# Second attention: row maxima computed half a batch further ahead, and the gated projection added to x on VectorE

## The chip, the cores and the metric

One core of one Trainium2 chip runs the whole program in one launch. The metric is the device time of an execution in microseconds (us). TensorE, VectorE, ScalarE, GpSimd and SyncE each run a queue of their own in order and meet only at semaphores. In the profile they are PE (PEld for its weight loads), DVE, ACT, POOL and SP.

## The reference

Two transformer blocks with adaptive layer norm act on x, which is 32 batches of 256 tokens by 128 features in float32. In both blocks

```
h = layernorm(x) * (1 + ca) + sa
x = x + ga * attention(h)
h = layernorm(x) * (1 + cb) + sb
x = x + gb * mixture_of_experts(h)
```

with ga and gb given per batch by a small product. Only the second block's attention is touched by the change:

```
q, k, v = split(h @ w_attn)              # 16 heads of 8 features
att = q k^T * 8 ** -0.5, causal mask
y = softmax(att) v, heads side by side
x = x + ga * (y @ w_proj)
```

The softmax needs the maximum of each row of att, since nothing bounds the scores here. In the first block the scores are capped by a tanh, and its attention takes no maxima.

## The kernel before, in words

The program has stages one behind the other: the first attention over 32 batches, the first routing and expert stage in 71 tiles of 256 rows, the second attention over 32 batches, the second expert stage in 71 tiles, and a last sum. The change lies in the second attention (`l == 1`).

**The pipeline.** Each engine has a function `step(b, stage)` with its order written out by hand. `steps` (L281) calls it for k = -4 to 38, and `stage(n, work)` does `work` for batch b+n if that batch exists. So a step of batch b holds the scores of b, the preparation of batches ahead and the finishing of those behind. Nothing but the order in these lists and the semaphores decides when something runs.

**Ahead of the scores.** GpSimd gathers the expert outputs of batch b+4 with four indirect transfers (`gather_y`, L546), ScalarE scales them with the gates (`gate_y`, L694), and GpSimd adds them to x (`combine_y`, L556). VectorE takes the layer norms' statistics and their inverse roots by a chain of small instructions (`step_roots`, L1303, with three rounds of Newton's method in `rsqrt`) for the front of batch b+3 and the back of batch b-2 at once, and normalizes. TensorE transposes h (`transposed_h`), ScalarE copies it (`copy_h`), TensorE multiplies it with w_attn (`qkv_products`), and ScalarE copies q and k to slots of 16 columns per head (`copy_slots`, L666). One column of a slot is a 1 in k and carries minus the row's maximum in q, so that the product gives the score less its maximum.

**The maxima.** q and k of batch b+1 are transposed (`transposed_q`, `transposed_k`) and copied (ScalarE `copy_qa`, L682; VectorE `copy_k`, L1368, which writes four copies of k with rows masked out). Then TensorE computes all scores of the batch in six groups to PSUM banks 2 and 3, adds the causal mask with one more product each (L982), and VectorE reduces each group to its maxima (`maxima`, L1376), 1024 columns at a time. Every group needs the banks free, so it waits for the reduction of the group before it (`max_done`). After the sixth, q is transposed again with the maxima in it (`transposed_qm`, L986), and ScalarE copies it (`copy_qm`, L688).

**The scores.** TensorE computes them for the second time, transposed, in six groups to PSUM banks 0 and 1. ScalarE takes the exponential of each group (`exponential`, L709), GpSimd clears what the causal mask forbids (`mask`, L527), and TensorE multiplies with v (`values`, L1006 and L1008). `four_groups(b, c, m)` (L941) issues score group c of batch b and maxima group m of batch b+1 interleaved, on different rows of the array. Both kinds of group come in the shapes 0, 1 and 2, the last with twice as many matmuls of half the width. A step's six score groups are paired as (0, none), (1, 0), (2, 1), (3, 2), (4, 3), (5, 4), and the maxima group 5 runs alone at the end of the step.

**Behind the scores.** The output is normalized, transposed, projected and multiplied by the gate on VectorE (`back_residual`, L1404). GpSimd adds it to x (`residual`, L530). Then follow the second layer norm (`back_norm`, GpSimd `back`), the router's product (`router_logits`), the ranking of experts on VectorE for each pair of batches (`compare`, `count`, `choose`, `pick`, `place_rows`), and the scatter of the rows to their expert's region by four indirect transfers of GpSimd per batch (`scatter_h`, L568, seven batches behind).

The functions that the diff touches, and what calls them:

## Time and profile before

| | us |
|---|---|
| median of 3 runs | 2183.91 |
| lowest and highest | 2170.39, 2185.13 |
| profiled execution | 2178.59 |
| its span | 2176.5 |

| engine | busy us | share of the span |
|---|---|---|
| PE | 1702.1 | 78% |
| DVE | 1278.3 | 59% |
| POOL | 1088.1 | 50% |
| ACT | 1056.3 | 49% |

Shares are means over stages with different limits, so they say little of the second attention by themselves. It runs from the first gather at 920.8 us to the first loads of the last expert stage at some 1765 us. The mean granted clock of TensorE over the span is 0.916 of 2.4 GHz.

### The profile page before, as it was taken

The page shows a single profiled execution, that of the slowest core. Times are in us where ns is not written, and L with a number is a line of the kernel's source. Part 1 is how long each engine was busy: PE and PEld are TensorE (multiplying, and loading weights), DVE is VectorE, ACT ScalarE, POOL GpSimd, SP SyncE. Part 2 cuts the span into 40 slices and gives each one's busy share as a digit, 9 for nine tenths or more (in the row PEclk, how much of TensorE's full clock was granted, in tenths as well). Part 3 has the DMA queues.
Part 4 walks back from the last instruction along what each step waited for, and adds up shares of the span by engine and source line. Part 5 has one row for each costly group of instructions (what it writes and reads, how often), then busy time and mean ns, then how long its engine had stood idle before and what let it go on. Part 6 is the DMA issues. An engine that isn't in the chain of part 4 may idle for free. (4 is left out here: it accounts for less than half of the span.)

```text
span 2176.5 us, 47757 instructions
## 1 busy us (share of the span) xinstructions
PE 1702.1 (78%) x16481; PEld 1220.0 (56%) x16481; DVE 1278.3 (59%) x3638; ACT 1056.3 (49%) x1771; POOL 1088.1 (50%) x1392
## 2 busy tenths in 40 slices
PE   5888888872678999748888888888888549999990
PEld 2444444441368888625555555555555338888880
DVE  6888888877911221135677777777776513333337
ACT  3999999991712222114444444444443113333336
POOL 2555555551054444234657777777765523344430
PEclk7999999995589999959999999999999569999995
DMA  1011110101056666510001111111110166666657
GB/s 51 21 36 36 36 34 29 36 26 31 0 163 183 187 185 181 134 29 15 23 26 36 35 36 36 38 37 34 38 30 26 39 165 199 198 199 197 203 177 232
DMA packets 135125, 185.88 MB, mean 85 GB/s; under 512 B 17899, under 2 KB 108015, under 8 KB 134944
## 3 DMA queue, kind: packets, MB, share of 16 engines
q1 hardware_dynamic: 116576, 148.32, 22.1%
q0 software_dynamic: 17280, 34.64, 6.7%
q8 instruction: 110, 1.80, 0.4%
q10 hardware_dynamic: 1088, 0.53, 0.2%
q14 instruction: 71, 0.58, 0.1%
HBM read 146.49 MB, written 37.85 MB: 85 GB/s over the span
## 5 line engine op out<-in xcount | busy, mean ns | idle before, releaser
L527 POOL TENSOR_SCALAR_AFFINE_SELECT probs_all<-probs_all 128x512 f32<-128x512 f32 (+1 forms) x384 | 316.7, 832 | 378.2 <-ACT probs_all L715 220.6
L1179 PE MATMUL ps<-xT,probs_all 128*128 128x256 f32 x1136 | 283.9, 393 | 40.5 <-DMA probs_all<-exp 27.1
L718 ACT ACTIVATE probs_all<-ps 128x1024 f32<-128x1024 f32 x192 | 196.5, 1023 | 225.7 <-PE ps L962 123.4
L643 POOL DMA_INDIRECT y_dram<-yo,ids x142 | 139.4, 982 | 228.9 <-issue 196.9
L1179 PEld LDWEIGHTS ps<-xT,probs_all 128*128 128x128 f32 x1136 | 207.6, 193 | 82.2 <-issue 33.5
L1653 DVE COPY xT<-ps 128x256 f32<-128x256 f32 x142 | 60.3, 424 | 316.2 <-PE ps L1167 316.2
L1203 PE MATMUL ps<-probs_all,tanh 128*128 128x128 f32 x1704 | 213.5, 275 | 1.8 <-DVE yo L1674 1.2
L1203 PEld LDWEIGHTS ps<-probs_all,tanh 128*128 128x128 f32 x1704 | 207.0, 192 | 6.0 <-issue 1.5
L1382 DVE TENSOR_REDUCE QKx<-ps 128x4 f32<-128x1024 f32 x128 | 156.8, 1225 | 79.0 <-PE ps L982 77.9
L715 ACT ACTIVATE probs_all<-tanh 128x1024 f32<-128x1024 f32 x192 | 199.1, 1077 | 0.0
L962 PE MATMUL ps<-QT,KT_all 32*128 32x256 f32 x1024 | 152.3, 413 | 59.2 <-ACT probs_all L718 31.6
L706 ACT ACTIVATE tanh<-ps 128x1024 f32<-128x1024 f32 x192 | 188.5, 1055 | 6.6 <-PE ps L913 6.6
L816 ACT ACTIVATE tanh<-ps 128x1024 f32<-128x1024 f32 x71 | 72.7, 1023 | 243.5 <-PE ps L1203 225.4
L623 POOL DMA_INDIRECT xg<-h_dram,idx x142 | 136.0, 958 | 79.6 <-POOL idx L619 55.0
L1006 PE MATMUL ps<-probs_all,Vx 128*32 128x256 f32 x2048 | 159.1, 395 | 4.8 <-POOL probs_all L527 3.0
L973 PE MATMUL ps<-KT_all,QTa 32*128 32x256 f32 x1024 | 151.1, 414 | 10.9 <-DVE QKx L1382 5.8
L552 POOL DMA_INDIRECT yin<-y_dram,slots x128 | 123.7, 967 | 66.3 <-issue 34.4
L824 ACT ACTIVATE tanh<-ps,probs_all 128x256 f32<-128x256 f32 x142 | 59.5, 470 | 184.5 <-PE ps L1179 184.5
L962 PEld LDWEIGHTS ps<-QT,KT_all 32*128 32x128 f32 x1024 | 99.0, 192 | 88.5 <-ACT probs_all L718 47.5
L1386 DVE TENSOR_REDUCE QKx<-ps 128x8 f32<-128x1024 f32 x64 | 78.4, 1226 | 109.0 <-PE ps L982 109.0
L1189 PE MATMUL ps<-oT,probs_all 128*128 128x256 f32 x568 | 134.4, 379 | 0.1
L1189 PEld LDWEIGHTS ps<-oT,probs_all 128*128 128x128 f32 x568 | 102.5, 190 | 11.3 <-issue 0.3
(278 smaller groups left out, 3543.1 us busy)
## 6 DMA issues: line engine op xcount, KB each, us to landing
probs_all<-exp SPq DMA_DIRECT2D x71, 707.0 KB, 4.3
probs_all<-exp SPq DMA_DIRECT2D x71, 512.0 KB, 4.2
modB<-mod_dram SPq DMA_DIRECT2D x64, 192.0 KB, 3.2
xg<-x_dram SPq DMA_DIRECT2D x71, 130.0 KB, 3.6
y_dram<-yo SPq DMA_DIRECT2D x71, 128.0 KB
probs_all<-y_dram SPq DMA_DIRECT2D x32, 256.0 KB, 4.0
X<-x SPq DMA_DIRECT2D x32, 128.0 KB, 3.0
h_dram<-hB SPq DMA_DIRECT2D x32, 128.0 KB, 3.2
```

The costliest lines, as they stand in the source:

```text
L527: nc.gpsimd.affine_select(out=v, in_=v, compare_op=ALU.is_ge, fill=0.0, base=0, pattern=[[0, v.shape[1]], [1, P]], channel_multiplier=-1). ...
L643: nc.gpsimd.indirect_dma_start(out=y_dram[1][:, :], out_offset=bass.IndirectOffsetOnAxis(ids[j % 8][:, s_:s_ + 1], 0), in_=yo[j % 4][:, s_ ...
L706: nc.scalar.activation(tanh[f][:, :], ps[:, 2 * f:2 * f + 2, :].rearrange("p a b -> p (a b)"), ACT.Tanh, scale=QK_SCALE / SOFTCAP).then_in ...
L715: nc.scalar.activation(dst, tanh[f][:, :], ACT.Exp, scale=SOFTCAP).then_inc(q["exp_done"][f], 1)
L718: nc.scalar.activation(dst, ps[:, 0:2, :].rearrange("p a b -> p (a b)"), ACT.Exp, scale=QK_SCALE).then_inc(q["exp_done"][f], 1)
L962: last = nc.tensor.matmul(ps[:, i, v * S:(v + 1) * S], KTf[b.parity][rows, 2 * kind + v, 0:P], QTm[b.parity][rows, kind * S:(kind + 1) * S ...
L973: nc.tensor.matmul(ps[:, 2 + i, v * S:(v + 1) * S], QTx[rows, kind_x * S + P:(kind_x + 1) * S], KTf[x.parity][rows, 2 * kind_x + v, :], st ...
L1006: last = nc.tensor.matmul(o, v[:, 0, :], probs[f][:, first:first + S], start=f == 0 and kind == 0, stop=False)
L1179: last = nc.tensor.matmul(o[:, f * ST:(f + 1) * ST], we[j.slot(4)][:, f * P:(f + 1) * P], xT[j.phase % 2][:, :], start=True, stop=True)
L1189: last = nc.tensor.matmul(ps[:, 6, g * ST:(g + 1) * ST], we[j.slot(4)][:, at:at + P], hz[j.phase % 2][:, f * ST:(f + 1) * ST], start=f == ...
L1203: last = nc.tensor.matmul(ps[:, bank, s_ * P:(s_ + 1) * P], hid[j.phase % 2][:, h0 + f * ST + s_ * P:h0 + f * ST + (s_ + 1) * P], we[j.slo ...
L1382: ins = V.reduce_max(QKs[:, b.parity, 1, 0, 8 * kind + 4 * half:8 * kind + 4 * half + 4, HD], ps[:, 2:4, :].rearrange("p r (v n) -> p (r v ...
```

## The change

Four things are done, all for the second attention alone except where said.

1. The maxima of batch x are spread over two steps: groups 0 to 2 in step x-2 beside the score groups 3 to 5, groups 3 to 5 in step x-1 beside the score groups 0 to 2. Every maxima group now has a score group beside it. The copies of q for the maxima get two buffers and the masked copies of k get four. Everything that feeds the maxima moves one step ahead (gathers, gates and sums at +5, front norm at +4, `transposed_h`, `copy_h`, `qkv_products` and `copy_slots` at +3), and the loop begins at k = -5.
2. `transposed_qm` and `copy_qm` move from the end of a step to its middle. The semaphore of the transposed q and k is one, and that of the second transposition is another.
3. VectorE adds the gated projection to x right behind the multiplication, and GpSimd's `residual` leaves the step.
4. The orders of all five queues are written anew. On VectorE the chain of roots is cut into three parts with reductions between them. `scatter_h` runs six batches behind and not seven, and `gather_y` stands first in GpSimd's step.

```diff
-        QTx = QTa[:, 0:4 * S].bitcast(f32)
+        QTx = [QTa[:, i * 4 * S:(i + 1) * 4 * S].bitcast(f32) for i in range(2)]
+        KTr = [KT_all[:, i * 8 * S:(i + 1) * 8 * S].bitcast(f32).rearrange("p (v n) -> p v n", v=4) for i in range(4)]
...
-            for k in range(-4, NB + 7):
+            for k in range(-5, NB + 7):
...
# GpSimd, step
-                        stage(0, mask, 0, 0)
-                        stage(4, gather_y)
-                        stage(0, mask, 0, 1)
-                        stage(0, mask, 0, 2)
-                        stage(1, values)
-                        stage(4, combine_y)
-                        stage(0, mask, 1, 0)
-                        stage(-2, back)
-                        stage(0, mask, 1, 1)
-                        stage(-1, residual)
-                        stage(0, mask, 1, 2)
-                        stage(-7, scatter_h)
+                        stage(5, gather_y)
+                        stage(0, mask, 0, 0)
+                        stage(1, values)
+                        stage(0, mask, 0, 1)
+                        stage(5, combine_y)
+                        stage(0, mask, 0, 2)
+                        stage(-2, back)
+                        stage(0, mask, 1, 0)
+                        stage(0, mask, 1, 1)
+                        stage(0, mask, 1, 2)
+                        stage(-6, scatter_h)
# ScalarE, step, as it is after (all lines but the first are moved)
+                        stage(0, exponential, 0, 0)
+                        stage(2, copy_qa)
+                        stage(0, exponential, 0, 1)
+                        stage(-1, copy_o)
+                        stage(0, exponential, 0, 2)
+                        stage(5, gate_y)
+                        stage(0, exponential, 1, 0)
+                        stage(-1, copy_y)
+                        stage(1, copy_qm)
+                        stage(0, exponential, 1, 1)
+                        stage(3, copy_h)
+                        stage(0, exponential, 1, 2)
+                        stage(-3, copy_h2)
+                        stage(3, copy_slots)
# TensorE
-                def four_groups(b, c, m):
-                    x = b.plus(1)
+                def four_groups(b, c):
+                    m = (c + 3) % 6
+                    x = b.plus(1 + c // 3)
...
# TensorE, step, as it is after
+                        four_groups(b, 0)
+                        stage(-1, values, 1, 1)
+                        stage(2, transposed_q)
+                        four_groups(b, 1)
+                        stage(-1, values, 1, 2)
+                        stage(2, transposed_k)
+                        four_groups(b, 2)
+                        stage(-1, transposed_o)
+                        stage(0, values, 0, 0)
+                        four_groups(b, 3)
+                        stage(0, values, 0, 1)
+                        stage(-1, transposed_y)
+                        stage(1, transposed_qm)
+                        four_groups(b, 4)
+                        stage(-1, projection)
+                        stage(0, values, 0, 2)
+                        stage(3, transposed_h)
+                        four_groups(b, 5)
+                        stage(-3, transposed_h2)
+                        stage(3, qkv_products, 0)
+                        stage(3, qkv_products, 1)
+                        stage(0, values, 1, 0)
+                        stage(-4, prefix)
+                        stage(-3, router_logits)
# VectorE, back_residual
+                    if l == 1:
+                        dve.wait_ge(q["attn_ready"], b.index(1, 1))
+                        xb = Xt[:, ds(b.index(S), S)]
+                        V.tensor_tensor(xb, xb, attn[:, :, :].rearrange("p t c -> p (t c)"), ALU.add).then_inc(q["x1_ready"], 1)
# VectorE, step, as it is after; step_roots 0 takes the statistics, 1 one round of Newton's method, 2 two more
+                        stage(1, maxima, 3, 4)
+                        stage(-4, compare)
+                        stage(1, maxima, 4, 5)
+                        stage(2, copy_k)
+                        step_roots(b, 0)
+                        stage(1, maxima, 5, 6)
+                        stage(-1, back_values)
+                        step_roots(b, 1)
+                        stage(2, maxima, 0, 1)
+                        step_roots(b, 2)
+                        stage(-4, count)
+                        stage(-5, place_rows)
+                        stage(2, maxima, 1, 2)
+                        stage(-1, back_residual)
+                        stage(4, front_norm)
+                        stage(-2, back_norm)
+                        stage(1, clear_maxima)
+                        stage(2, maxima, 2, 3)
+                        stage(-4, choose)
+                        stage(-3, back_logits)
+                        stage(-4, pick)
```

## Rows read from the trace of the kernel before

**Rows 1.** Stretches of the second attention: busy us and instructions of each engine, PEclk, DMA.

```profile
940.00:980.00 40.00, 24.41 (x102) 14.21 (x102) 17.50 (x49) 5.80 (x15) 13.91 (x18) 0.54 0.11 28
1100.00:1700.00 600.00, 507.51 (x6291) 325.39 (x6290) 440.81 (x1134) 277.90 (x456) 418.93 (x519) 0.99 0.12 33
```

**Rows 2.** All exponentials by their line, the second attention: durations, first and last start.

```profile
L718 ACT ACTIVATE probs_all<-ps x192: 1001/1023/1027, 982.2 to 1706.4; 128x1024 f32<-128x1024 f32 x192
```

**Rows 3.** ACT in order of time over one batch: start, us, instruction, idle before it.

```profile
1203.43 1.02 ACT L718 ACTIVATE probs_all<-ps 128x1024 f32<-128x1024 f32 x1 [1.30 <-PE ps L966]
1209.17 0.60 ACT L692 ACTIVATE QT<-ps 128x512 f32<-128x512 f32 x1 [4.71 <-PE ps L926]
1211.14 1.02 ACT L718 ACTIVATE probs_all<-ps 128x1024 f32<-128x1024 f32 x1 [1.37 <-PE ps L962]
...
1219.90 1.28 ACT L700 ACTIVATE yin<-yin,G 128x128 f32<-128x128 f32 x4
1221.07 1.02 ACT L718 ACTIVATE probs_all<-ps 128x1024 f32<-128x1024 f32 x1
...
1226.28 1.02 ACT L718 ACTIVATE probs_all<-ps 128x1024 f32<-128x1024 f32 x1 [1.30 <-PE ps L966]
```

**Rows 4.** PE in order of time in the same batch.

```profile
1216.01 0.38 PE L966 MATMUL ps<-QT,KT_all 32*128 32x128 f32 x2 [0.56 <-DVE QKx L1382]
...
1217.33 1.46 PE L888 MATMUL ps<-wqkv_sb,hT 128*128 128x384 f32 x4
...
1225.03 0.38 PE L966 MATMUL ps<-QT,KT_all 32*128 32x128 f32 x2 [0.47 <-DVE QKx L1382]
...
1226.67 0.64 PE L1006 MATMUL ps<-probs_all,Vx 128*32 128x256 f32 x8
```

**Rows 5.** DVE in order of time in the next batch.

```profile
1230.93 1.21 DVE L1372 TENSOR_TENSOR KT_all<-ps,own_rows 128x1024 f32<-128x1024 f32 x1
...
1232.18 0.26 DVE L1326 BATCH_NORM_STATS2 stF<-X 128x6 f32<-128x128 f32 x1
...
1236.46 0.60 DVE L1299 TENSOR_SCALAR hF<-X,mvF,roots 128x128 f32<-128x128 f32 x2
1237.10 1.23 DVE L1382 TENSOR_REDUCE QKx<-ps 128x4 f32<-128x1024 f32 x1
1238.24 0.35 DVE L1398 RECIPROCAL rec<-ps 128x32 f32<-128x32 f32 x1
...
1239.03 0.60 DVE L1299 TENSOR_SCALAR hB<-X,mvB,roots 128x128 f32<-128x128 f32 x2
...
1244.24 0.49 DVE L1441 TENSOR_TENSOR tanh<-tanh,earlier 128x256 f32<-128x256 f32 x1
...
1245.37 0.41 DVE L1409 TENSOR_TENSOR attn<-ps,modB 128x256 f32<-128x256 f32 x1
```

**Rows 6.** POOL in order of time: mask, first transfer of a scatter, first and last of a gather.

```profile
1204.63 1.09 POOL L527 TENSOR_SCALAR_AFFINE_SELECT probs_all<-probs_all 128x1024 f32<-128x1024 f32 x1 [0.30 <-ACT probs_all L718]
1205.88 1.04 POOL L575 DMA_INDIRECT x_dram<-permB,places  x1 [0.16 <-issue]
...
1213.14 0.97 POOL L552 DMA_INDIRECT yin<-y_dram,slots  x1 [0.18 <-issue]
...
1216.98 1.00 POOL L552 DMA_INDIRECT yin<-y_dram,slots  x1 [0.30 <-issue]
```

**Rows 7.** All gathers' and all gates' lines: durations in ns, first and last start.

```profile
L552 POOL DMA_INDIRECT yin<-y_dram,slots x128: 940/955/1023, 920.8 to 1603.5; - x128
L700 ACT ACTIVATE yin<-yin,G x128: 385/405/413, 927.2 to 1607.2; 128x128 f32<-128x128 f32 x128
```

**Rows 8.** One VectorE instruction of two SBUF inputs, beside masks of GpSimd and alone.

```profile
1195.89 1.23 DVE L1433 TENSOR_TENSOR tanh<-LG 128x256 f32<-128x256 f32 x1
...
1693.71 0.43 DVE L1433 TENSOR_TENSOR tanh<-LG 128x256 f32<-128x256 f32 x1
```

**Rows 9.** The run-in and the run-out: DVE's last maxima ahead of the first score, POOL's last scatter.

```profile
976.98 1.23 DVE L1386 TENSOR_REDUCE QKx<-ps 128x8 f32<-128x1024 f32 x1 [3.13 <-PE ps L982]
...
1759.22 0.97 POOL L575 DMA_INDIRECT x_dram<-permA,places  x1 [0.30 <-issue]
```

More of the change, by code:

```diff
@@ L374, in step @@
                 def step(b, stage):
-                    stage(4, front_loads)
+                    stage(4 + l, front_loads)
                     stage(0, back_loads)
@@ L666, in copy_slots @@
                 def copy_slots(b):
-                    wait(act, q["tq_psum"], b.index(2, -2))
+                    wait(act, q["tqm_psum"], b.index(1, -1))
                     act.wait_ge(q["qkv_psum"], b.index(2, 2))
@@ L877, in transposed_h @@
                         wait(pe, q["qa_ready"], b.index(1, 0))
+                        wait(pe, q["qk_ready"], b.index(1, -1))
                     for t in range(2):
@@ L961, in four_groups @@
                                 rows = slice(64 * half + 32 * i, 64 * half + 32 * i + 32)
-                                last = nc.tensor.matmul(ps[:, i, v * S:(v + 1) * S], KTf[b.parity][rows, 2 * kind + v, 0:P],
+                                last = nc.tensor.matmul(ps[:, i, v * S:(v + 1) * S], KTr[b.index() % 4][rows, 2 * kind + v, 0:P],
                                                         QTm[b.parity][rows, kind * S:(kind + 1) * S], start=True, stop=True)
@@ L965, in four_groups @@
                                 rows = slice(64 * half + 32 * i, 64 * half + 32 * i + 32)
-                                last = nc.tensor.matmul(ps[:, i, v * P:(v + 1) * P], KTf[b.parity][rows, v, P:S],
+                                last = nc.tensor.matmul(ps[:, i, v * P:(v + 1) * P], KTr[b.index() % 4][rows, v, P:S],
                                                         QTm[b.parity][rows, (v // 2) * S + P:(v // 2 + 1) * S], start=True, stop=True)
@@ L989, in transposed_qm @@
                     if b.plus(1).exists():
-                        pe.wait_ge(q["qkv_ready"], b.index(2, 4))
-                    slots_transposed(b, 0, 4, q["tq_psum"])
+                        pe.wait_ge(q["qa_ready"], b.index(1, 2))
+                    else:
+                        wait(pe, q["qk_ready"], b.index(1, 0))
+                    slots_transposed(b, 0, 4, q["tqm_psum"])
                 def values(b, f, kind):
@@ L1285, in rsqrt, with newton @@
                 c.link(V.tensor_scalar(r.bitcast(i32), i0.bitcast(i32), -1.0, float(MAGIC), ALU.mult, ALU.add))
-                for _ in range(3):
+                chain_n["n"] = n
+                newton(c, 1)
+            def newton(c, times):
+                r, v, i0, a = [roots[:, i, 0:chain_n["n"]] for i in range(4)]
+                for _ in range(times):
                     c.link(V.tensor_tensor(a, r, r, ALU.mult))
@@ L1303, in step_roots @@
                 def step_roots(b, part):
-                    if b.index() < -3 or b.index() >= NB + 2:
+                    if b.index() < -3 - l or b.index() >= NB + 2:
+                        return
+                    if part == 2:
+                        newton(chain["r"], 2)
+                        chain["r"].end()
                         return
```

76 lines of the change are left out of this document (20 added, 56 removed).

## The prediction

> **What bounds the kernel now.** I read the stretches first, to see how full each engine is inside the second attention, then the exponentials' own line for the length of a batch, then one batch on ACT, PE, DVE and POOL for what each step waits on. Between 1100 and 1700 us PE is busy 85% of the time, DVE 73%, POOL 70% and ACT 46% [rows 1]. No engine is full, so waits set the pace. Six exponentials make a batch. The first starts at 982.2 and the last at 1706.4 [rows 2], and first to sixth of one batch take 1226.28 - 1211.14 = 15.1 us [rows 3], so a batch costs (724.2 - 15.1) / 31 = 22.87 us.
>
> The reader is to see one hole per batch. The sixth exponential of a batch starts at 1203.43 and the first of the next at 1211.14 [rows 3], 7.71 us later. The least distance of two is 2.84 us: 1.02 for the exponential, 0.57 until the next group of matmuls starts (0.56 of idle PE stands in rows 4), 1.25 from there to its exponential (1225.03 [rows 4] to 1226.28 [rows 3]). So the boundary costs 4.9 us too much. ACT's wait of 4.71 us ahead of the copy QT [rows 3] names the cause: the last two maxima, the transposition with the maxima in it and its copy must all end before the next batch's first score. This is what the change takes off the path. Were nothing else near, a batch would fall to 18.0 us.
>
> **Part 1, the maxima ahead, and the new orders.** The lone sixth group of maxima (about 1.6 us of PE with its mask product, by the pair at 1225.03 to 1226.67 [rows 4]) goes beside a score group, and PE's work falls from 22.87 x 0.85 = 19.3 us to 17.8. The copies' extra buffers, the merged semaphore and SP's loads one step earlier cost nothing. SP has a whole step for two small loads, and without that cover it would be one load's latency. But three other chains come up, and I follow them from E, the end of a batch's last exponential (1204.45 in rows 3).
>
> *Transfers and gates.* The last mask waits for E, and the scatter's first transfer starts at E + 1.43 (1205.88 [rows 6]). Four transfers take 4.84 us (1213.14 to 1216.98 + 1.00 [rows 6]), so the scatter ends at E + 6.3. Before, the first mask of the next batch stood between scatter and gather, and the gate behind the copies. Now the gather follows at once: E + 6.6 to E + 11.4. The first gather began at 920.8, so it ended at 925.6, and its gate began at 927.2 [rows 7], which makes 1.6 us to land. The gate, now ahead of the fourth exponential on ACT, starts at E + 13.0 and holds ACT for 1.2 (1219.90 to 1221.07 [rows 3]). The fourth exponential cannot start before E + 14.2, and PE's values of the first mask, now behind the gather too, say nearly the same (mask done at E + 12.2, values 0.6, score group, 1.25). So the fourth score group starts near E + 13.
>
> *VectorE from there.* It must reduce group 0, do the last two rounds of roots, count or place rows, and reduce group 1, before the sixth score group may start, for each maxima group waits for the reduction before it. The reduction starts 1.5 after the group (estimate: the next matmul after the group follows at 1.32 [rows 4], and the result a little later). Then 1.14 (1237.10 to 1238.24), the roots 1.2 to 1.6 (the whole chain of statistics and roots is 4.28, 1232.18 to 1236.46, six of its 21 links in this part), 1.13 for counting (1244.24 to 1245.37), 1.23 for the second reduction [rows 5] and 0.14 to PE. That is 6.3 to 6.8. The exponential loop alone would ask 5.7. The sixth exponential then starts 1.25 later and ends at E + 13 + 6.6 + 2.27 = **E + 21.9**, which is the length of a step.
>
> *VectorE without the transfers.* At the boundary PE does the score group 1.64 (1225.03 to 1226.67), h2's transposition 0.4, the qkv products 1.3, values 0.6 [rows 4] and the router's product 0.5 (the two unlisted ones are estimates from their like). This 4.4 us tail starts 2.3 ahead of E, so the next step's first group starts at E + 2.1. The first reduction starts 1.5 behind it; to the fourth group VectorE has three reductions (3 x 1.14), a free slot of 1.7, the k copy 1.13 (rows 5, 1230.93) and the statistics 1.4: E + 11.5. The reduction of group 0 comes another 0.5 later, for the output's normalization (0.79, 1238.24 to 1239.03) and the first round of roots (1.3) stand ahead of it. With 6.3 to 6.8 and 2.3 behind that, a step is 20.6 to 21.1 us. I take the upper end, 21.05, where scatter or gather is absent, since masks stretch VectorE's small instructions.
>
> The first bound holds in steps 6 to 26, which have both a scatter and a gather: 21 x (22.87 - 21.9) = 20 us gained. The second holds in ten others: 10 x (22.87 - 21.05) = 18. The last step holds no maxima and changes by nothing. The ends of the unknown: all 31 steps at 21.05 would gain 56, none below 22.87 gives 0. I take 38, since each term has a row, and the stall has moved to "exponential waits for the gate" and "score group waits for the reduction".
>
> **The run-in.** Before the first score, nine maxima groups run one after the other and not six. TensorE is at 0.54 of 2.4 GHz here [rows 1], near its lower level, and a group costs 3.13 + 1.23 = 4.4 us [rows 9]: 3 x 4.4 = 13, and the boundary tail once more, 4. It costs **+17 us** (between 10, if half the groups hide under the gathers, and 20). **The run-out.** GpSimd scatters without pause until 1759.22 [rows 9], long after the last exponential at 1706.4 [rows 2]. One batch's scatter now happens a step earlier: **-5 us** (4.84 and a gap; to -9 if later transfers land sooner).
>
> **Part 2, the add.** GpSimd loses one instruction ahead of the last mask, where it waits for the exponential anyway (0.30 of idle [rows 6], and more now). VectorE gains one of 0.43 us, by the same shape alone, or 1.23 beside masks [rows 8]. It lies between the reductions of groups 1 and 2, under PE's tail of 4.4 us, where VectorE has add, two norms (1.3), reduction and, in every second step, the choice (0.9): 4.3 with the multiplication. So I cost it at 0. If that cover is gone, 0.43 to 1.23 x 32 = 14 to 39 us, in steps with a choice half of it.
>
> The row shows an instruction of VectorE with two SBUF inputs at 0.43 us alone and at 1.23 while GpSimd masks [rows 8]. The Trainium skill, GPSIMD Engine Reference, Specifications, says GpSimd's SBUF interfaces are shared with VectorE and contend with VectorE instructions of two SBUF inputs. By that rule the trace agrees, and the add at 1.23 would end 0.8 later; in 16 steps with a choice the prefix product would be late by it, 13 us less gain. The same page, Engine selection, puts a two-input add on VectorE as about twice as fast; alone, the trace agrees, and neither changes the sum.
>
> **Sum.** 2183.9 - 38 + 17 - 5 = 2158 us. The rows are of an execution of 2178.6 (span 2176.5), 5 below the median. The differences hold for either, and I count from the median.
>
> **Rivals.**
>
> *A, the transfers hide.* If the fourth exponential does not wait for the gate, VectorE's chain alone sets all 31 steps, at 20.9 us: 61 gained, 12 lost at the ends, **2135**. For it: masks and reductions have slack of about a microsecond each. Against it: the scatter and gather are 10 us of one queue [rows 6], in one piece.
>
> *B, nothing is left.* VectorE is now in a chain with GpSimd's masks beside it, and small instructions are stretched. With 22.4 us in all steps: 31 x 0.47 = 15 gained, 12 lost at the ends, **2181**. By the skill's rule above, this case is the likelier the more two-input instructions fall beside masks.
>
> *C, slower.* The gate waits at the head of ACT's queue for the gather to land, and every exponential behind it waits too. The gather of 6.6 to 11.4 behind E lands after 1.6 us only while no scatter is in flight, as in the run-in [rows 7]; behind a scatter it may take 4 or more. Such a step takes 24.5: 21 x 1.6 = 34 lost, 18 gained, 12 lost at the ends, **2212**. It decides from a step of 23.2 on for no gain at all (21 x 0.3 = 6 = 18 - 12), and from 24.2 for 1% slower. Against it: 128-row transfers are small beside 33 GB/s of traffic [rows 1].
>
> *D.* That the work isn't moved as said I hold to be excluded by the diff; the loop bounds, offsets and semaphores agree.
>
> **How the numbers follow.** About 1% is what a measurement of this kernel can tell from no change, which is 22 us: 2162 and 2206. Forecast 0.48 (own range 2142 to 2174), A 0.18, B 0.19, C 0.15. Faster by over 1%: three fifths of the forecast and A, 0.47. Within 1%: the rest and most of B, 0.37. Slower: C and a little, 0.16. The range 2130 to 2200 takes in A and B and the lower part of C.
>
> **What would show it.** In the changed kernel's trace: (1) no wait near 4.7 us ahead of the copy QT, and the boundary between exponentials near 5 us and not 7.7; (2) the fourth exponential preceded by a wait for the gathered rows at the gate; if there is none, A; (3) steps of 21.9 between 1150 and 1600 us, shorter before and after; (4) PE waits for reductions ahead of the fifth and sixth groups; (5) the first exponential near 999 us and not 982.2; (6) one scatter less behind the last exponential. A step above 22.87, or a first exponential past 1010, would make it wrong.

## The result, and the profile of the changed kernel

The changed kernel takes **2225.65 us** (median of 4 runs, 2219.98 to 2228.2), the kernel before 2181.88 in its four. The ratio is 1.0207, with an interval of 1.0163 to 1.0251: the change costs about 44 us. The prediction was 2158, so the sign is wrong, and the time lies outside the range. The profiled execution took 2228.2 us, its span is 2226.4.

The first view to read is the exponentials' own line, which answers to [rows 2], then the stretch and its waits, which answer to [rows 1].

```profile
L718 ACT ACTIVATE probs_all<-ps x192: 998/1024/1029, 998.3 to 1751.6; 128x1024 f32<-128x1024 f32 x192
```

The first exponential starts 16.1 us later than before, the last 45.2 later. So the run-in costs 16.1, as predicted (17), and the batches between cost 29.1 more, where 38 less were predicted. GpSimd's last scatter starts at 1803.24, 44.0 later than in [rows 9]. The 5.9 us that are left of the 49.9 between the spans lie in the last expert stage, whose code is the same: from the last scatter to the end of the span it is 417.3 before, 423.2 after, and between 416.0 and 424.5 in the experiments that follow.

Engines in the stretch 1100 to 1700 us (length; busy time with instructions of PE, weight loads, DVE, ACT, POOL; granted clock; DMA share; GB/s), and then the costliest waits there (total us, times, longest):

```profile
1100.00:1700.00 600.00, 479.16 (x5923) 293.43 (x5922) 451.63 (x1089) 271.54 (x433) 377.17 (x468) 0.93 0.11 32
```

```profile
PEld ps L1008 <- POOL probs_all L528: 96.5, 45, 3.7
DVE QKx L1391 <- PE ps L982: 86.6, 71, 2.1
ACT yin L700 <- DMA yin<-y_dram,slots: 78.2, 20, 4.5
PE ps L1008 <- POOL probs_all L528: 76.6, 39, 3.4
...
POOL permB L542 <- DVE permB L1305: 70.2, 13, 7.0
```

PE does less (85% busy before, 80% now), and the granted clock of this stretch fell from 0.99 to 0.93. The old wait ahead of the copy QT is gone. In its place stand three: ACT's gate waits for gathered rows, 4 us in nearly every step; PE's product with v waits for GpSimd's mask; and GpSimd's `back` (L542) waits for VectorE's norm (L1305), on permB 70.2 us, on the other buffers hB and permA another 59.9.

The step lengths show where. From each batch's first exponential to the next one's:

| mean step, us | steps 0 to 6 | steps 7 to 26 | steps 27 to 30 |
|---|---|---|---|
| before | 22.97 | 22.74 | 22.56 |
| changed | 22.10 | 25.09 | 19.60 |

Steps 7 to 26, which hold both a scatter and a gather, lose 20 x 2.35 = 47 us (the prediction counted 21 of them, from step 6 on). The eleven others gain 18. One such step in the changed kernel, first ACT, then POOL, PE and DVE (start, us, instruction, idle time before it and what ended it):

```profile
1298.10 1.02 ACT L718 ACTIVATE probs_all<-ps 128x1024 f32<-128x1024 f32 x1 [1.38 <-PE ps L966]
...
1314.12 1.28 ACT L700 ACTIVATE yin<-yin,G 128x128 f32<-128x128 f32 x4 [4.16 <-DMA yin<-y_dram,slots]
1316.43 1.02 ACT L718 ACTIVATE probs_all<-ps 128x1024 f32<-128x1024 f32 x1 [1.03 <-PE ps L962]
...
1323.81 1.02 ACT L718 ACTIVATE probs_all<-ps 128x1024 f32<-128x1024 f32 x1 [2.09 <-PE ps L966]
```

```profile
1298.72 0.68 POOL L542 TENSOR_TENSOR permB<-permB,modB 128x256 f32<-128x256 f32 x1 [4.49 <-DVE permB L1305]
1299.49 0.68 POOL L543 TENSOR_TENSOR permB<-permB,modB 128x256 f32<-128x256 f32 x1
1300.12 2.27 POOL L528 TENSOR_SCALAR_AFFINE_SELECT probs_all<-probs_all 128x512 f32<-128x512 f32 x3
1302.54 1.04 POOL L576 DMA_INDIRECT x_dram<-permA,places  x1 [0.16 <-issue]
...
1311.57 0.96 POOL L553 DMA_INDIRECT yin<-y_dram,slots  x1 [0.30 <-issue]
1312.54 0.64 POOL L528 TENSOR_SCALAR_AFFINE_SELECT probs_all<-probs_all 128x512 f32<-128x512 f32 x1
1313.12 0.39 POOL L519 COPY Vx<-qkv 128x256 f32<-128x256 f32 x1
1313.48 0.62 POOL L528 TENSOR_SCALAR_AFFINE_SELECT probs_all<-probs_all 128x512 f32<-128x512 f32 x1
...
1318.01 1.09 POOL L528 TENSOR_SCALAR_AFFINE_SELECT probs_all<-probs_all 128x1024 f32<-128x1024 f32 x1 [0.20 <-POOL X L566]
```

```profile
1313.24 1.08 PE L1008 MATMUL ps<-probs_all,Vx 128*32 128x256 f32 x8 [3.41 <-POOL probs_all L528]
1314.25 0.80 PE L962 MATMUL ps<-QT,KT_all 32*128 32x256 f32 x2
...
1318.26 0.48 PE L962 MATMUL ps<-QT,KT_all 32*128 32x256 f32 x2
...
1322.56 0.38 PE L966 MATMUL ps<-QT,KT_all 32*128 32x128 f32 x2 [1.44 <-DVE QKx L1391]
```

```profile
1314.77 0.16 DVE L1295 SCALAR_TENSOR_TENSOR roots<-roots 128x4 f32<-128x4 f32 x1
1316.89 1.23 DVE L1391 TENSOR_REDUCE QKx<-ps 128x4 f32<-128x1024 f32 x1 [1.96 <-PE ps L982]
1318.03 1.08 DVE L1293 TENSOR_TENSOR roots<-roots 128x4 f32<-128x4 f32 x1
1319.15 0.16 DVE L1294 SCALAR_TENSOR_TENSOR roots<-roots 128x4 f32<-128x4 f32 x1
...
1319.93 0.16 DVE L1295 SCALAR_TENSOR_TENSOR roots<-roots 128x4 f32<-128x4 f32 x1
...
1321.19 1.22 DVE L1391 TENSOR_REDUCE QKx<-ps 128x4 f32<-128x1024 f32 x1
```

E, the end of the sixth exponential of the batch before, is 1298.10 + 1.02 = 1299.12. The prediction's chain against the trace, behind E:

| | predicted | measured |
|---|---|---|
| scatter's first transfer | 1.43 | 3.42 |
| gather's end | 11.4 | 13.4 |
| landing, from its last issue's end | 1.6 | 1.6 |
| gate | 13.0 | 15.0 |
| fourth exponential | 14.2 | 17.3 |
| end of the sixth, the step's length | 21.9 | 25.7 |

**The first 2.0 us** are GpSimd's queue. `back` stands ahead of the masks (1,0), (1,1) and (1,2) of its step, and VectorE's norm, which now follows the add late in VectorE's step, ends at 1298.7. The three masks then run together, 2.27 us, and only behind them the scatter. In the kernel before one mask of 1.09 was left to do after E [rows 6]. **The next 1.0** is TensorE: after a wait of 3.41 us the eight products take 1.08 where they take 0.64 in [rows 4], and the score matmuls behind them 0.80 and not 0.48. The fourth exponential waits for these (1.03 us) and not for the gate, which ended at 1315.40. **The last 0.8** is between the fourth exponential and the sixth (7.4 us, 6.6 predicted). TensorE's sixth group waits 1.44 us there for VectorE's reduction L1391 of 1321.19, and the last two rounds of the roots stand ahead of it: six instructions from 1318.03 to 1320.09, 2.06 us where 1.2 to 1.6 were predicted. The first of them takes 1.08 and ends at 1319.11, when GpSimd's mask ends at 1319.10; the next takes 0.16. The roots' first part is off the path in this step: it ends at 1314.93, and the reduction behind it waits 1.96 us for TensorE. All 13 instructions that write the roots take 4.72 us of busy time per step between 1140 and 1640 us, and 2.55 in the kernel before.

### The profile page after: what moved, and what is told of

It is laid out like the page before. It is cut to its first block and busy times, and to the rows that moved or that the text cites. A ratio compares the mean times of both kernels' runs of the same rounds, so it can differ in the third digit from the quotient of the medians.

```text
span 2226.4 us, 47812 instructions
## 1 busy us (share of the span) xinstructions
PE 1705.8 (77%) x16480; PEld 1208.3 (54%) x16481; DVE 1325.0 (60%) x3683; ACT 1068.2 (48%) x1771; POOL 1061.8 (48%) x1360
## 3 DMA queue, kind: packets, MB, share of 16 engines
q1 hardware_dynamic: 116576, 148.32, 21.9%
## 5 line engine op out<-in xcount | busy, mean ns | idle before, releaser
L1008 PE MATMUL ps<-probs_all,Vx 128*32 128x256 f32 x2048 | 167.3, 413 | 85.2 <-POOL probs_all L528 83.3
L1391 DVE TENSOR_REDUCE QKx<-ps 128x4 f32<-128x1024 f32 x128 | 156.7, 1224 | 123.0 <-PE ps L982 122.6
L962 PE MATMUL ps<-QT,KT_all 32*128 32x256 f32 x1024 | 161.1, 434 | 34.6 <-DVE QKx L1391 23.3
L973 PE MATMUL ps<-KT_all,QTa 32*128 32x256 f32 x1024 | 164.1, 443 | 5.4 <-DVE QKx L1391 2.4
L1008 PEld LDWEIGHTS ps<-probs_all,Vx 128*32 128x32 f32 x2048 | 44.6, 111 | 159.7 <-POOL probs_all L528 123.3
L889 PE MATMUL ps<-wqkv_sb,hT 128*128 128x384 f32 x256 | 105.1, 536 | 15.9 <-ACT hT L663 15.9
```

Source lines behind the costliest of these rows:

```text
L962: last = nc.tensor.matmul(ps[:, i, v * S:(v + 1) * S], KTr[b.index() % 4][rows, 2 * kind + v, 0:P], QTm[b.parity][rows, kind * S:(kind + 1 ...
L973: nc.tensor.matmul(ps[:, 2 + i, v * S:(v + 1) * S], QTx[x.parity][rows, kind_x * S + P:(kind_x + 1) * S], KTr[x.index() % 4][rows, 2 * kin ...
L1008: last = nc.tensor.matmul(o, v[:, 0, :], probs[f][:, first:first + S], start=f == 0 and kind == 0, stop=False)
L1391: ins = V.reduce_max(QKs[:, b.parity, 1, 0, 8 * kind + 4 * half:8 * kind + 4 * half + 4, HD], ps[:, 2:4, :].rearrange("p r (v n) -> p (r v ...
```

## The experiments

Two theories stood at the start. *Queue*: GpSimd's order does it, `back` waiting ahead of three masks, and scatter and gather in one piece behind them. *VectorE* (the rival): the chain of reductions and stretched small instructions on VectorE sets the step, with part 2's add in it, and GpSimd's order does not matter. After the fourth kernel the rival was made narrower. *Sharing*: VectorE's small instructions stand still while GpSimd computes, and what stands ahead of a reduction of the maxima is paid for, since TensorE's next group waits for that reduction.

| kernel | median us | ratio to before | first and last exponential | steps 7 to 26 | roots per step |
|---|---|---|---|---|---|
| before | 2175 to 2182 | 1 | 982.2, 1706.4 | 22.74 | 2.55 |
| changed | 2225.65 | 1.0207 (1.0163 to 1.0251) | 998.3, 1751.6 | 25.09 | 4.72 |
| e1_back_behind_masks | 2212.22 | 1.0139 (1.0116 to 1.0163) | 999.2, 1739.5 | 24.45 | 4.28 |
| e2_add_on_gpsimd | 2224.91 | 1.0208 (1.0176 to 1.0239) | 1000.0, 1753.1 | 25.11 | 4.63 |
| e3_gather_behind_mask | 2190.58 | 1.0046 (1.0032 to 1.0060) | 995.1, 1716.1 | 24.12 | 5.09 |
| e4_both_orders | 2184.07 | 1.0012 (0.9995 to 1.0028) | 996.7, 1714.5 | 23.94 | 5.05 |
| e5_add_alone | 2182.13 | 1.0029 (1.0013 to 1.0044) | 981.9, 1711.9 | 23.02 | 2.55 |
| e6_short_masks | 2121.19 | 0.9750 (0.9729 to 0.9771) | 993.4, 1652.2 | 21.31 | 2.92 |
| e7_roots_early | 2180.65 | 1.0028 (1.0012 to 1.0045) | 997.5, 1711.2 | 22.65 | 3.80 |
| e8_roots_early_alone | 2203.88 | 1.0138 (1.0116 to 1.0159) | 991.8, 1732.4 | 24.39 | 3.44 |
| e9_newton_behind_maxima | 2164.82 | 0.9957 (0.9941 to 0.9972) | 992.2, 1688.6 | 21.83 | 2.50 |
| e10_short_masks_before | 2167.65 | 0.9962 (0.9942 to 0.9982) | 981.1, 1703.1 | 22.72 | 2.21 |
| e11_compare_first | 2154.79 | 0.9896 (0.9868 to 0.9924) | 995.7, 1681.3 | 21.64 | 2.91 |
| e12_compare_first_pool_add | 2154.40 | 0.9894 (0.9865 to 0.9924) | 995.8, 1681.3 | 21.55 | 2.90 |

The kernel before ran again beside each group of kernels, hence its medians. Gains between kernels are worked out below from their ratios, times 2180 us. Steps and roots are us, from each one's profiled execution; the roots are those between 1140 and 1640 us.

### GpSimd's and ScalarE's orders

**e1_back_behind_masks.** The changed kernel, with one move on GpSimd:

```diff
                         stage(0, mask, 0, 2)
-                        stage(-2, back)
                         stage(0, mask, 1, 0)
                         stage(0, mask, 1, 1)
+                        stage(-2, back)
                         stage(0, mask, 1, 2)
```

> The changed kernel (2225.7 us), but GpSimd's back (the second layer norm's scale and shift) stands behind the masks of groups 3 and 4 and not ahead of them. Queue theory: in the changed kernel back waits about 5 us at the head of GpSimd's queue for VectorE's norm, three masks, the scatter and the gather are queued behind it, and the scatter begins 3.4 us after the last exponential and not 1.4. Here two masks are done in that wait, the scatter begins some 1.2 us earlier in each of 26 steps, and the time is about 2190 us. Rival, VectorE theory: the chain of reductions and stretched small instructions on VectorE sets the step, GpSimd's order does not matter, and the time is within 6 us of 2225.

It gained 15 us, against 35 expected and at most 6 by the rival. So the queue behind `back` is real, but the smaller part. The trace shows where the rest went. Over steps 7 to 26 the scatter starts 1.5 us earlier on the mean (1.2 expected) and the fourth exponential 1.6 earlier, but from there to the sixth it is now 8.4 us and not 7.5.

**e2_add_on_gpsimd.** The changed kernel without VectorE's add (the four lines behind `attn_ready`), and with `stage(-1, residual)` ahead of `back` on GpSimd.

> The changed kernel with the add of the gated projection back on GpSimd, right ahead of back, where GpSimd waits anyway; VectorE does one instruction less. Queue theory: within 6 us of 2225, for the add is hidden on either engine. VectorE theory: 0.42 us less in each of 32 steps on the engine that sets the pace, and the norm and back each come 0.4 earlier: about 2211 us.

Nothing changed (1.0208 and 1.0207). The add is not the cause, in either direction.

**e3_gather_behind_mask.** The changed kernel with the gather behind the first mask, the sum behind the third, `back` behind the fourth, and the gate behind the fourth exponential. The four moves were not tried one by one:

```diff
-                        stage(5, gather_y)
                         stage(0, mask, 0, 0)
+                        stage(5, gather_y)
                         stage(1, values)
                         stage(0, mask, 0, 1)
-                        stage(5, combine_y)
                         stage(0, mask, 0, 2)
-                        stage(-2, back)
+                        stage(5, combine_y)
                         stage(0, mask, 1, 0)
+                        stage(-2, back)
...
-                        stage(5, gate_y)
                         stage(0, exponential, 1, 0)
+                        stage(5, gate_y)
```

> The changed kernel with the gather behind the first mask and not ahead of it (as before the change), the sum of the gathered rows behind the third mask, and on ScalarE the gates behind the fourth exponential and not ahead of it. Queue theory: TensorE's wait of 3.4 us for the first mask and ScalarE's of 4.2 us for the gathered rows both go, a step with scatter and gather falls from 25.1 us to about 21.5, and the time is about 2145 us. VectorE theory: 2215 us or more.

**e4_both_orders.** The same with `back` one place later still, behind mask (1,1).

> Both edits: the gather behind the first mask with the gates behind the fourth exponential, and back behind the masks of groups 3 and 4. Queue theory: about 2140 us, a little below the gather's edit alone, since the transfers then have slack and back's wait matters less. VectorE theory: 2215 us or more.

These two take 35 and 43 us off the changed kernel, where about 80 and 85 were expected. The waits of gate and of products are gone: between 1100 and 1700 us TensorE's wait for the mask falls from 76.6 to 6.5 us, the gate's for the transfers from 78.2 to 9.2. The seven steps without a scatter fall to 20.37 us, below the 21.05 of the prediction. Steps 7 to 26 stay at 23.94, so the queue theory did not explain them. The rival's 2215 or more missed as well: each theory had a part. TensorE's waits name VectorE there:

```profile
L962 PE MATMUL ps<-QT,KT_all 32*128 32x256 f32 x832 | 123.0, 411 | 69.3 <-DVE QKx L1391 44.5 <-DVE QKx L1395 24.7 <-ACT probs_all L718 0.2
```

and VectorE and GpSimd, in order of time in e4_both_orders, show what the reduction of L1391 stands behind:

```profile
1316.53 0.42 DVE L1410 TENSOR_TENSOR y<-ps,rec 128x256 f32<-128x256 f32 x1
1316.60 0.40 POOL L519 COPY Vx<-qkv 128x256 f32<-128x256 f32 x1
1316.87 1.78 DVE L1284 TENSOR_SCALAR roots<-mvF 128x2 f32<-128x2 f32 x1
1316.95 1.67 POOL L528 TENSOR_SCALAR_AFFINE_SELECT probs_all<-probs_all 128x512 f32<-128x512 f32 x2
...
1318.57 0.15 DVE L1284 TENSOR_SCALAR roots<-mvB 128x2 f32<-128x2 f32 x1
...
1319.75 1.23 DVE L1391 TENSOR_REDUCE QKx<-ps 128x4 f32<-128x1024 f32 x1
1319.80 0.72 POOL L563 TENSOR_TENSOR ycomb<-yin 128x256 f32<-128x256 f32 x1 [1.17 <-ACT yin L700]
```

An instruction on two columns takes 1.78 us and ends at 1318.65, when the two masks end at 1318.62; its twin behind it takes 0.15. The reduction, which reads PSUM, takes 1.23 beside GpSimd's addition as it does alone. The Trainium skill, SBUF — State Buffer, "SBUF: two separate sides", says that VectorE and GpSimd share a pair of SBUF ports under an exclusive lock, that whoever starts first has it for a whole instruction while the other stands still, and that a VectorE instruction asks for it when it has two SBUF inputs or one in a two-port mode. With these rows the trace agrees that the small instruction stands still and the reduction does not. It stood still through two masks here, though, and no row shows in which mode it runs.

### The add by itself

**e5_add_alone.** The kernel before with part 2 only: VectorE's add in, GpSimd's `residual` out.

> The kernel before the change with the second part alone: VectorE adds the gated projection to x in the second attention and GpSimd's residual leaves the step; nothing else moves. Both theories expect no difference that can be measured (within 6 us of before, 2179.4), since neither engine is on the path there. If the add itself is what costs, it is 14 to 39 us slower.

It costs 6 us (1.0029, 1.0013 to 1.0044), and the roots stay at 2.55. The prediction's zero for the add was nearly right.

### What stands still on VectorE

**e6_short_masks.** e4_both_orders with masks that clear one column per head in the second attention (most of the causal mask is left out):

```diff
-                    v = v.rearrange("p (h n) -> p h n", h=4 if kind < 2 else 8)[:, :, 0:P]
+                    v = v.rearrange("p (h n) -> p h n", h=4 if kind < 2 else 8)[:, :, 0:P if l == 0 else 1]
...
-                                            pattern=[[0, v.shape[1]], [1, P]], channel_multiplier=-1).then_inc(q["masked"][f], 1)
+                                            pattern=[[0, v.shape[1]], [1, v.shape[2]]], channel_multiplier=-1).then_inc(q["masked"][f], 1)
```

> The kernel with both orders mended (2184.1), where in the second attention GpSimd's six masks per batch clear one column of each head and not 128, so most of the causal mask is left out and the output is another; every wait and every other instruction stays. Sharing theory: VectorE's chain of roots takes 5.0 us of busy time per step there against 2.6 before the change, since its small instructions of SBUF operands stand still while GpSimd computes on SBUF, and that is what holds a step with scatter at 23.8 us against 20 without. With short masks the roots fall to below 3.5 us and a step to about 21.3: 2184 - 50 = 2134 us. Rival, transfer theory: the scatter's and gather's own queue time holds these steps; only the masks' own 2.5 us matter where GpSimd is late, and the time stays above 2165.

57 us less than e4_both_orders, and the roots fall from 5.05 to 2.92 us. The step falls by 2.6, the roots' busy time by 2.1. This alone doesn't part standing still from GpSimd's shorter queue.

**e7_roots_early.** e4_both_orders with VectorE's roots earlier, so that their first part falls beside the transfers' issue:

```diff
                         stage(1, maxima, 3, 4)
-                        stage(-4, compare)
+                        step_roots(b, 0)
                         stage(1, maxima, 4, 5)
+                        stage(-4, compare)
                         stage(2, copy_k)
-                        step_roots(b, 0)
-                        stage(1, maxima, 5, 6)
-                        stage(-1, back_values)
                         step_roots(b, 1)
-                        stage(2, maxima, 0, 1)
+                        stage(1, maxima, 5, 6)
+                        stage(-1, back_values)
                         step_roots(b, 2)
+                        stage(2, maxima, 0, 1)
```

> The kernel with both orders mended (2184.1), with VectorE's chain of roots a place earlier: statistics right behind the first reduction of the step, one round of Newton's method behind the copy of k, the other two behind the output's normalization and ahead of the next reduction; the comparison of experts one place later. Most of it then runs while GpSimd issues transfers and not while it masks. Sharing theory: roots below 4 us of busy time per step, a step about 22.5, 2184 - 30 = 2154 us, which would beat both kernels. Transfer theory: no gain, 2180 or more.

No gain (1.0028 and 1.0012). Its trace says why: the first part of the roots now takes 0.16 each beside transfers, but the last two rounds stand ahead of the same reduction and meet the masks there.

```profile
1298.31 0.16 DVE L1293 TENSOR_TENSOR roots<-roots 128x4 f32<-128x4 f32 x1
...
1300.83 2.02 DVE L1293 TENSOR_TENSOR roots<-roots 128x4 f32<-128x4 f32 x1
```

```profile
1297.32 0.96 POOL L553 DMA_INDIRECT yin<-y_dram,slots  x1 [0.30 <-issue]
...
1301.16 1.67 POOL L528 TENSOR_SCALAR_AFFINE_SELECT probs_all<-probs_all 128x512 f32<-128x512 f32 x2
```

Also, its steps 0 to 6 rose from 20.37 to 22.69, which took back what steps 7 to 26 gained (23.94 to 22.65).

**e8_roots_early_alone.** The changed kernel with this order of VectorE, and GpSimd and ScalarE as changed.

> The changed kernel (2225.7) with that order of VectorE alone; GpSimd's and ScalarE's orders stay as the change has them. Queue theory with sharing: the norm is done some 1.5 us earlier, so back and the scatter come earlier by as much, but the gate still waits for the gather: about 2200 us. Queue theory without sharing: 2220 or more.

15 us less than the changed kernel, and its median near the 2200 expected. So the place of the roots counts in the changed kernel as well.

**e9_newton_behind_maxima.** e7_roots_early with one exchange:

```diff
                         stage(-1, back_values)
-                        step_roots(b, 2)
                         stage(2, maxima, 0, 1)
+                        step_roots(b, 2)
```

> e7_roots_early with one more move on VectorE: the last two rounds of the roots stand behind the reduction of group (2;0), not ahead of it. In the trace of e7_roots_early the first of these six instructions stands beside the two masks behind the gather and takes 1.61 to 2.02 us, the other five 0.19 each, so 2.6 to 3.0 us lie ahead of the reduction for which TensorE's fifth group waits (exponentials (1,0) to (1,1): 4.56 and 5.52 us there, least 2.84). Sharing theory (small VectorE instructions stand still while GpSimd computes, and what stands ahead of a reduction is paid for): that distance falls by about 2 us in each of 26 steps, -52 from 2180.65 less what comes back at the norms: about 2140, and the roots stay near 3.8 us per step or lower. Rival (the distance is set by GpSimd's masks and TensorE's values, the reduction is only late beside them): within 10 us of 2180.

15 us less than e7_roots_early, and at 2164.82 faster than the kernel before (0.9941 to 0.9972). It does the same instructions as e7_roots_early in the same buffers; only one reduction no longer stands behind six instructions on four columns. The exchange takes them out of that place and away from the masks at once: the roots fall from 3.80 to 2.50 us, and the fourth exponential to the sixth from 8.2 to 6.7, while the fourth comes 0.7 later. The gain is well under half of the 40 expected. The steps now alternate: 20.2 us in one, 22.9 in the next, where the router's comparison stands ahead of a reduction in the same way.

**e10_short_masks_before.** The kernel before with e6_short_masks' masks.

> The kernel before with the second attention's masks cut to one column per head, as in e6_short_masks (most of the causal mask is left out, so the exponentials of later keys stay in). It separates what the short masks are worth in the old order. In the old order the boundary of the batches is set by the maxima, their transposition and the copy QT (4.7 us of wait in ACT), not by masks, and the roots take 2.55 us per step. Sharing theory: this kernel gains little, 5 to 15 us against 2179 (before), much less than the 63 us between e4_both_orders and e6_short_masks. Rival (the short masks' gain is plain queue time of GpSimd, 5 us less work per batch whatever the order): 40 us or more here too.

8 us less than before, in the expected 5 to 15. So short masks are worth 8 us in the old order and 57 in that of e4_both_orders. The masks' duration as such did not bound the old kernel; the new order made it do so.

**e11_compare_first.** e9_newton_behind_maxima with the comparison at the very start of VectorE's step:

```diff
+                        stage(-4, compare)
                         stage(1, maxima, 3, 4)
                         step_roots(b, 0)
                         stage(1, maxima, 4, 5)
-                        stage(-4, compare)
```

> e9_newton_behind_maxima with one more move on VectorE: the comparison of the router's choice (two additions-like instructions of 128x256, two SBUF inputs) goes from between the reductions of groups 4 and 5 to the very start of the step, where VectorE is idle for 1.2 us and GpSimd only issues transfers. In e9's trace steps alternate 20.2 and 22.9 us; in a long one the comparison takes 0.41 + 1.28 (the second beside a mask) ahead of the k copy, TensorE waits 2.35 us for the reduction of group 5, and exponentials (0,2) to (1,0) are 5.47 apart and not 3.6. If what stands ahead of a reduction on VectorE sets the step: the long steps of the middle fall by about 1.8 us, 10 to 13 of them, so 2165 - 18 to 24 = about 2143, ratio 0.985. Rival (long steps are long through the counting and its stretched instructions behind group (2;0), or the time comes back there): 2155 to 2165.

13 us less than e9_newton_behind_maxima, where 18 to 24 were expected, and **1.0% faster than the kernel before** (0.9868 to 0.9924). The line of the exponentials and the same stretch as above:

```profile
L718 ACT ACTIVATE probs_all<-ps x192: 1012/1024/1027, 995.7 to 1681.3; 128x1024 f32<-128x1024 f32 x192
```

```profile
1100.00:1700.00 600.00, 507.60 (x6424) 315.98 (x6420) 480.41 (x1240) 287.50 (x462) 415.01 (x510) 0.95 0.12 35
```

In steps 7 to 26 the long ones are still 22.3 to 23.7 and most short ones 20.2, so the comparison was only a part of the long steps; counting and placing, which alternate too, were not taken apart.

**e12_compare_first_pool_add.** e11_compare_first with the add back on GpSimd, between mask (1,0) and mask (1,1).

> e11_compare_first with the add of the gated projection given back to GpSimd, behind mask (1,0) and ahead of mask (1,1), and taken from VectorE. It asks what part 2 of the change is worth once VectorE's order no longer holds the score groups up. In e9's trace the add takes 0.42 to 0.83 us on VectorE, in a stretch in which TensorE waits 0.7 us for the next reduction, and GpSimd stands idle 1.5 to 1.9 us ahead of `back`. Theory (the add has cover on either engine): within 8 us of e11. Rival A (it delays the norms on VectorE and with them GpSimd's back, mask and scatter): this kernel is 10 to 20 us faster than e11. Rival B (on GpSimd it delays mask (1,1), and every small VectorE instruction beside it): 10 to 20 slower.

The same (0.9894 and 0.9896). Part 2 of the change is worth nothing in the good order either.

## Why the prediction was wrong

**Right.** The wait ahead of the copy QT is gone and the boundary between exponentials is 5.3 us (1323.81 to the next batch's first at 1329.07), about 5 predicted. The run-in cost 16.1, 17 predicted. The steps other than 7 to 26 gained 18, 18 predicted, but only in the sum: the first seven gained 6.1 (22.1 and not 21.05), the last four 11.9 (19.6 and not 21.05). Two errors that cancel are luck. The gathered rows land 1.6 us behind the issue's end. The add is near nothing (6 us lost in e5_add_alone, no difference in e2_add_on_gpsimd and e12_compare_first_pool_add).

**Wrong, the step that failed: "the scatter's first transfer starts at E + 1.43".** It took GpSimd's order behind E from the kernel before, where one mask is left. The text counted the transfers of the moved queue but not the instruction with a wait that stood ahead of the masks. In the new list `back` is ahead of three masks, and VectorE's norm, which it waits for, is behind the add and five of the step's reductions, where it was behind one. That is 2.0 us in the step shown (1.9 on the mean), and 1.0 for TensorE behind the longer wait. Both together answer for 3.0 of the 3.8 us between 21.9 and 25.7 there.

**Wrong, a term mis-sized: VectorE's part from the fourth group to the sixth, "6.3 to 6.8", with the last two rounds of the roots at "1.2 to 1.6" in it.** Means over steps 7 to 26, in us behind E:

| | scatter starts | gate | fourth exponential | from it to the sixth | end of the sixth |
|---|---|---|---|---|---|
| predicted | 1.4 | 13.0 | 14.2 | 6.6 | 21.9 |
| changed | 3.3 | 14.9 | 16.6 | 7.5 | 25.1 |
| e1_back_behind_masks | 1.8 | 13.5 | 15.0 | 8.4 | 24.4 |
| e4_both_orders | 2.0 | behind the fourth | 13.2 | 9.7 | 23.9 |
| e9_newton_behind_maxima | 2.6 | behind the fourth | 14.1 | 6.7 | 21.8 |

With the first error mended alone (e1_back_behind_masks) the gate comes near its 13.0, and the step is still 2.5 too long: of the 1.6 us by which the fourth exponential comes earlier, VectorE's part takes back 0.9. The two rounds were sized from the kernel before, where the chain stands mostly beside nothing. In the new order they meet GpSimd's work: from the first of the six to the last it is 2.3 us in the changed kernel, 2.8 in e1_back_behind_masks and 2.2 in e4_both_orders. In e4_both_orders the roots' first part meets the masks too, ahead of the reduction of group 0, which starts 2.4 us behind the fourth exponential and 0.4 in the changed kernel. [rows 8] had shown the stretch for one instruction, and the prediction priced it there at 0.8 us and in rival B at a little, without asking which instructions stand beside masks in the new lists. e9_newton_behind_maxima shows the price: an exchange of one place is worth 15 us, and steps 7 to 26 come to the 21.9 of the prediction, by another way.

**A smaller one: the run-out.** The last scatter starts 51.6 us behind the last exponential, 52.8 before: 1.2 gained and not 5. The premise, scatters "without pause until 1759.22", did not hold in the kernel before either, where GpSimd stands idle for 4.09 us ahead of the last eight transfers:

```profile
1750.32 0.97 POOL L575 DMA_INDIRECT x_dram<-permA,places  x1 [4.09 <-issue]
```

In the changed kernel it is 5.91 us, ahead of the last four.

**The rivals.** C had the sign and nearly the place (the gate at the head of ACT's queue waits for the gather), and its 2212 was 14 short. But its mechanism, a late landing behind a scatter, did not occur: 1.6 us. The gather *started* late. B named the stretch on VectorE as what would use up the gain; an earlier place of the roots in the changed kernel gave 15 us back (e8_roots_early_alone). A did not occur in this order. Its step of 20.9 appeared only when the transfers were moved out of the way: 20.37 in the seven steps of e4_both_orders without a scatter. The chance of 0.15 for C and 0.16 for slower was too low, for each queue's new order had been read for what it issues and not for what waits in it.

**What stays open.** How much of the 57 us of e6_short_masks is GpSimd's shorter queue and how much VectorE standing still: the 2.1 us of roots per step, over 20 steps, would be 43, but e7_roots_early, e9_newton_behind_maxima and e11_compare_first together got 25 with full masks. Which of the four moves of e3_gather_behind_mask gave its 35 us is not shown, nor how much of the 15 us of e9_newton_behind_maxima is place and how much standing still. Why the steps 0 to 6 are 20.4 us in e4_both_orders and 22.2 in e11_compare_first was not tried either; seven steps by 1.8 us would be another 13 us (estimate).

## What to carry to other kernels

When work is moved to run further ahead, write out each queue's new list with, beside every instruction, whom it waits for and what stands behind it: here one waiting instruction ahead of three masks, two of them ready, delayed the transfers behind them by 2 us in each step. Moving one item of such a list by a place or two was worth 13 to 15 us, three times over. In this kernel small VectorE instructions on SBUF did best beside GpSimd's DMA issues, and behind the instruction that another engine waits for. And mend one queue at a time with a look at the next: e1_back_behind_masks gave the transfers 1.5 us per step, and the step fell by only 0.6 (25.09 to 24.45).

## What the runs showed of the hardware

**A small VectorE instruction can wait for a run of GpSimd's, not only for one.** In e4_both_orders a TENSOR_SCALAR of 128x2 with one SBUF input took 1.78 us, as long as two masks back to back (1.67), and in e7_roots_early a TENSOR_TENSOR of 128x4 took 2.02 beside a copy and two masks; alone they take 0.15 to 0.17. I had expected a stretch by some factor, as [rows 8] look (1.23 and 0.43), and for large instructions. It is a wait for the end of a GpSimd instruction, whatever the size. Of the 273 instructions on the roots between 1140 and 1640 us of e4_both_orders, 83 take more than 0.3 us, and every one of these ends 0.01 to 0.04 us behind the end of a GpSimd computation. 56 of them stood beside one such instruction, 15 beside two and 12 beside three; what decides this no run here shows. None of the short ones (0.2 us or less) lies wholly beside a GpSimd computation, but while GpSimd issues indirect transfers they run as they do alone (0.16 at 1298.31 in e7_roots_early).

**TensorE's clock falls behind most long waits.** Three stretches of the changed kernel (columns as above) around the wait of 3.41 us:

```profile
1303.00:1309.00 6.00, 5.50 (x89) 3.49 (x86) 4.58 (x7) 3.21 (x5) 4.51 (x5) 1.00 0.14 45
1309.00:1314.00 5.00, 1.59 (x14) 0.70 (x12) 4.68 (x13) 0.96 (x1) 4.34 (x6) 0.91 0.23 56
1314.00:1320.00 6.00, 5.90 (x58) 3.56 (x54) 3.73 (x12) 3.79 (x8) 3.37 (x5) 0.79 0.00 0
```

PE is busy for 1.59 of 5 us, and in the next six its granted clock is 0.79 of 2.4 GHz on the mean, in part at the lower of its two levels, 1.2 GHz. The score matmuls take 0.80 and 0.64 us there and 0.48 and 0.38 at the full clock. So a wait of 3.4 us cost about 1 more behind it, which is the step of 1.0 in the table of the chain. It is not so each time: between 1140 and 1640 us the changed kernel has 17 waits of TensorE of over 2.5 us, and over the 6 us behind them the mean clock is 0.5 to 0.75 for 14 and 1.00 for three. The kernel before has no such wait there, and its clock is 1.00.
